# Attention scores made two banks at a time, and rows turned a step earlier, in a fused two-layer decoder

## The chip, the cores and the metric

The kernel runs on one core of a Trainium2 chip. The core has TensorE (PE: matmuls and transposes), VectorE (DVE), ScalarE (ACT), GpSimd (POOL) and SyncE (SP, which only issues DMAs here), each with its own queue of instructions; they meet through semaphores. The metric is the device time of one execution in microseconds (us), lower is better; the number given is the median of several runs.

## The reference

Sixteen tiles of 128 rows with 256 features go through two decoder layers. Each layer is attention, cross-attention and a mixture of experts, each behind a layer norm and with a residual:

```
x = x + linear_attention(layernorm(x))          # layer 0, 32 heads, ReLU features
x = x + cross_attention(layernorm(x), ctx)      # layer 0: the stage "xa"
x = x + top-2 of 8 experts(layernorm(x))
x = x + causal_attention(layernorm(x))          # layer 1: the stage "sa"
x = x + attention_over_heads(layernorm(x), ctx)
x = x + top-6 of 40 experts(layernorm(x))

def softmax_attention(q, k, v):                 # per tile of 128 rows, 16 heads of 16 features
    scores = einsum('bhqd,bhkd->bhqk', q, k) / sqrt(16)      # sa: masked to the lower triangle
    return einsum('bhqk,bhkd->bhqd', softmax(scores), v) @ Wo + bo
```

Only the stages xa and sa are changed. Both are made by one function, `softmax_attention`, called once with `pre="xa"` (keys and values from the context) and once with `pre="sa"` (keys and values from x, a causal mask, and the expert rows of the layer before gathered and added in passing).

## The kernel before, in words

A sequence is one tile of 128 rows, so attention never leaves a tile. The 16 tiles are taken in 4 groups (`i`) of 4 tiles (`t`); two tiles in a row are a pair (`h = t // 2`), and the layer norm, the transposes of the normed rows into `xnT` (`turn` on TensorE, `turned` on ScalarE) and the projections to queries, keys and values are done for a pair at once, all through one PSUM bank `mx`. So a project, a copy out by another engine and the next project alternate on that bank.

The order of the work is written by hand, engine by engine, in the function `body` of each engine. One step of `body` is one tile `t`. It finishes tile `t` and starts tile `t+1`. I call the step of a pair's first tile step A (`first` is true) and that of its second tile step B; the first tile of the next pair is called the next pair's tile.

The scores of one tile are 16 heads x 128 x 128 numbers, in four PSUM banks `sc0` to `sc3` of four heads each. Then, for one tile: TensorE makes the scores (`score`), VectorE takes the maximum of each bank (`largest`, into `nm`), ScalarE takes the exponentials of each bank in four instructions (`exponentials`, into `p` with sums `z`), VectorE inverts the sums of two banks at a time (`inverse`, into `rz`), GpSimd multiplies bank by bank (`scale`, back into `p`), TensorE transposes each bank (`turn_p`, into `tp`, two PSUM banks in turns), VectorE copies banks 0 to 2 and ScalarE bank 3 to `pT` (`copied`), TensorE multiplies by the values (`weigh`, into `py`), ScalarE copies (`y_turned`), TensorE applies Wo (`output`), and VectorE adds to `xs` (`resid`). Exponentials of a bank of tile `t+1` overwrite `p` of that bank, so they wait until the transposes of tile `t` for that bank are done.

The kernel before makes all four banks of scores at once: `score(i, t + 1)` is the first thing of a step and waits until all exponentials of tile `t` are done. Each matmul of a score uses 32 of the 128 rows of the PE array (`tile_position=(32 * b, 0)`), bank b in row group b. The transposes of the next pair's rows (`turn`) come in step A, right after the scores. In sa, GpSimd also issues four gathers (`gather`) in step B between the small operations of the layer norm (`pair_rstd`) and `scale`, and VectorE adds gathered rows (`combined`) in step A.

## Time and profile before

| | |
|---|---|
| median of 3 runs | 1579.19 us (1578.23 to 1579.78) |
| the profiled execution: its time, its span | 1580.72 us, 1579.0 us |
| mean granted TensorE clock | 0.845 |
| busy, share of the span | PE 68%, DVE 54%, ACT 42%, POOL 45% |
| stage xa, from its first scores to its last residual | 153 to 315 us |
| stage sa, the same | 702 to 883 us |

The profile is of one execution. An engine's busy time is the union of its instructions; PE's is modelled at the ends of matmuls, so starts of matmuls are the better guide. The rows below carry start and length of instructions in us from the start of the span; what stands in brackets is the engine's idle time just before and what ended it. PE matmuls of float32 with 256 columns are recorded as two passes, and a row `x16` is 16 such passes.

### The profile page before, as it was taken

How to read it: one execution, taken by the hardware profiler on the slowest of the kernel's cores; microseconds unless marked ns; L12 is line 12 of the kernel's file. 1: busy time of each engine (PE TensorE's matmuls, PEld its weight loads, DVE VectorE, ACT ScalarE, POOL GpSimd, SP SyncE). 2: the span in 40 equal slices, each digit the busy share in tenths (PEclk: the TensorE clock that was granted, in tenths of full speed). 3: DMA queues.
4: the chain of work that ended last, by engine and by line, in shares of the span. 5: the costliest groups of instructions: out<-in, count | busy, mean ns of one | idle time of the engine just before them, and what ended most of it. 6: DMA issues, size and time to landing. Idle time of an engine off the chain costs nothing. (4 is left out here: it accounts for less than half of the span.)

```text
span 1579.0 us, 28960 instructions
## 1 busy us (share of the span) xinstructions
PE 1076.1 (68%) x8711; PEld 818.0 (52%) x8712; DVE 850.8 (54%) x2060; ACT 666.0 (42%) x2342; POOL 704.7 (45%) x837
## 2 busy tenths in 40 slices
PE   4785888764699999837888548886211108888840
PEld 2553666552588898725666336665211106666630
DVE  1534676563465555427886636654477713447652
ACT  1221777620345454415666247765022204444420
POOL 2774555416686000036774425433077750026564
PEclk9899999955799999958999969997655559999975
DMA  8225133102343111030000236650154424567743
GB/s 284 73 83 165 61 120 120 61 1 87 114 141 106 53 50 43 34 92 28 27 27 1 68 59 115 107 95 17 54 179 149 157 85 150 160 178 231 220 146 101
DMA packets 129756, 159.44 MB, mean 101 GB/s; under 512 B 13648, under 2 KB 106126, under 8 KB 129664
## 3 DMA queue, kind: packets, MB, share of 16 engines
q1 hardware_dynamic: 114816, 119.68, 26.9%
q0 software_dynamic: 14848, 38.59, 7.8%
q8 instruction: 51, 0.84, 0.2%
q14 instruction: 41, 0.34, 0.1%
HBM read 88.72 MB, written 72.88 MB: 102 GB/s over the span
## 5 line engine op out<-in xcount | busy, mean ns | idle before, releaser
L2103 POOL DMA_INDIRECT se_got<-back,m_place x96 | 98.9, 1031 | 156.1 <-DMA back<-se_yr 123.5
L1862 POOL DMA_INDIRECT sent<-rt_n_xn,m_place x96 | 103.3, 1076 | 53.5 <-issue 28.0
L1065 ACT ACTIVATE ha_p<-ha_sc,ha_nm 128x128 f32<-128x128 f32 x256 | 92.1, 411 | 70.0 <-PE ha_tp L1163 49.2
L924 POOL TENSOR_TENSOR ha_p<-ha_p,ha_rz 128x512 f32<-128x512 f32 x64 | 65.3, 1041 | 114.5 <-DVE ha_rz L959 114.5
L445 POOL DMA_INDIRECT sa_got<-back_rows,place x32 | 32.9, 1027 | 179.2 <-POOLq L32 170.5
L1649 DVE TENSOR_TENSOR gb_hb<-gb_ph,sp_b 128x512 f32<-128x512 f32 x92 | 63.6, 692 | 89.9 <-PE gb_ph L1733 88.0
L608 ACT ACTIVATE sa_p<-sa_sc,sa_nm 128x128 f32<-128x128 f32 x256 | 91.1, 392 | 37.4 <-DVE sa_nm L489 33.8
L608 ACT ACTIVATE xa_p<-xa_sc,xa_nm 128x128 f32<-128x128 f32 x256 | 91.1, 393 | 26.9 <-PE xa_tp L693 15.5
L1733 PE MATMUL gb_ph<-gb_xh,sp_wh 128*128 128x256 bf16 x368 | 101.5, 276 | 0.7 <-issue 0.7
L1733 PE MATMUL gb_ph<-gb_xl,sp_wh 128*128 128x256 bf16 x368 | 101.5, 276 | 0.0
L1733 PE MATMUL gb_ph<-gb_xh,sp_wl 128*128 128x256 bf16 x368 | 101.5, 276 | 0.0
L436 POOL TENSOR_TENSOR xa_p<-xa_p,xa_rz 128x512 f32<-128x512 f32 x64 | 65.1, 1044 | 66.7 <-DVE xa_rz L493 66.7
L436 POOL TENSOR_TENSOR sa_p<-sa_p,sa_rz 128x512 f32<-128x512 f32 x64 | 67.1, 1071 | 50.8 <-DVE sa_rz L493 50.7
L1683 ACT ACTIVATE gb_hf<-gb_hb 128x512 f32<-128x512 f32 x92 | 57.8, 629 | 75.5 <-DVE gb_hb L1649 75.5
L2169 ACT ACTIVATE se_yr<-se_py 128x512 f32<-128x512 f32 x64 | 38.2, 597 | 110.0 <-PE se_py L2228 110.0
L2115 DVE TENSOR_TENSOR se_hf<-se_sg,se_pg 128x256 f32<-128x256 f32 x64 | 26.9, 422 | 90.0 <-ACT se_sg L2159 89.6
L1653 DVE TENSOR_TENSOR gb_hl<-gb_hf,gb_hh 128x512 bf16<-128x512 f32 x92 | 73.1, 794 | 0.6 <-ACT gb_hh L1685 0.6
L2208 PE MATMUL se_pg<-m_wh,se_xh 128*128 x256 | 70.6, 276 | 1.3 <-DVE se_xl L2111 0.7
L1747 PE MATMUL gb_py<-sp_wh,gb_hh 128*128 x368 | 70.3, 273 | 0.3 <-DVE gb_hl L1653 0.3
L1747 PE MATMUL gb_py<-sp_wl,gb_hh 128*128 x368 | 70.2, 273 | 0.0
L1747 PE MATMUL gb_py<-sp_wh,gb_hl 128*128 x368 | 70.2, 273 | 0.0
L2208 PE MATMUL se_pg<-m_wh,se_xl 128*128 x256 | 70.1, 274 | 0.0
(397 smaller groups left out, 3329.6 us busy)
## 6 DMA issues: line engine op xcount, KB each, us to landing
sent<-sp_zero SPq DMA_DIRECT2D x8, 2048.0 KB, 8.0
se_xr<-sent SPq DMA_DIRECT2D x64, 256.0 KB, 3.1
back<-se_yr SPq DMA_DIRECT2D x64, 256.0 KB, 3.3
rt_stage<-in_L_ffn_w SPq DMA_DIRECT2D x32, 384.0 KB, 3.9
sp_stage<-in_L_ffn_w SPq DMA_DIRECT2D x32, 256.0 KB, 2.7
sp_stage<-in_L_ffn_w POOLq DMA_DIRECT2D x32, 256.0 KB, 3.0
sent_rows<-sp_zero SPq DMA_DIRECT2D x1, 5888.0 KB, 19.2
gb_xr<-sent_rows SPq DMA_DIRECT2D x23, 256.0 KB, 2.8
```

Source lines behind the costliest of these rows:

```text
L436: pool.tensor_tensor(p[:, b], p[:, b], rz[:, b, :].unsqueeze(2).to_broadcast([P, 4, P]), ALU.mult).then_inc(S["scaled"], 1)
L608: op = act.activation(p[:, b, j, :], sc[b][:, j, :], ACT.Exp, bias=nm[:, b, j:j + 1], accum_out=z[:, b, j:j + 1])
L924: pool.tensor_tensor(p[:, b], p[:, b], rz[:, b, :].unsqueeze(2).to_broadcast([P, 4, P]), ALU.mult).then_inc(S["scaled"], 1)
L1065: op = act.activation(p[:, b, j, :], sc[b][:, j, :], ACT.Exp, bias=nm[:, b, j:j + 1], accum_out=z[:, b, j:j + 1])
L1649: dve.tensor_tensor(hb[:, u % 2], ph[u % 4][:], b1, ALU.add).then_inc(S["biased"], 1)
L1653: dve.tensor_tensor(hl[:, u % 4], hf[:, u % 2], hh[:, u % 4], ALU.subtract).then_inc(S["lo"], 1)
L1683: act.activation(hf[:, u % 2], hb[:, u % 2], ACT.Gelu_apprx_tanh)
L1733: op = pe.matmul(ph[u % 4][:, j, :], W[w][:, bass.ds(e * 2, 1), at:at + P].rearrange("p a n -> p (a n)"), x[:, m % 4, kc, :], start=(n == ...
L1747: op = pe.matmul(py[m % 2][:, a * C:(a + 1) * C], h[:, u % 4, j, a * P:(a + 1) * P], W[w][:, bass.ds(e * 2 + 1, 1), at:at + C].rearrange(" ...
L1862: pool.indirect_dma_start(out=M["sent"], out_offset=bass.IndirectOffsetOnAxis(ap=M["place"][:, g * TG + t, c:c + 1], axis=0), in_=Bs[g % 2 ...
L2103: pool.indirect_dma_start(out=got[:, t, c, :], out_offset=None, in_=M["back"][0:2 * done[g] * P, :], in_offset=bass.IndirectOffsetOnAxis(a ...
L2208: op = pe.matmul(pg[m % 2][:, a, :], x[:, m % 2, kc, a, :], part(w, es[2 * m + a], kc * C), start=(n == 0), stop=(n == 3 * KC - 1))
```

## The change

Scores are made in two calls per tile, `score(i, t, 0)` for banks 0 and 1 and `score(i, t, 1)` for banks 2 and 3, each with its own semaphore count. The call for banks 2 and 3 of tile `t+1` stands inside step `t`; the call for banks 0 and 1 stands one step earlier still, in step `t-1`, and waits only for the exponentials of banks 0 and 1 of the tile before. The matmuls themselves are the same in number and shape. VectorE's `largest` for banks 0 and 1 goes with it to the end of the earlier step. `turn` and `turned` of the next pair's rows move from step A to the end of the step B before it; the queries' projection is split into two halves around `weigh`; `pair_apply`, `values`, `copied` and `inverse` on VectorE stand in a new order; `y_turned` stands after bank 2 in both steps. GpSimd's program is unchanged.

```diff
         def _(dve):
             def largest(i, t, b):
-                dve.wait_ge(S["scored"], i * TG + t + 1)
+                dve.wait_ge(S["scored"], i * 2 * TG + 2 * t + b // 2 + 1)
 ...
             def body(i, last):
-                for t, h, first, follows, more, ahead in steps(last):
+                for t, h, first, follows, second, more, ahead in steps(last):
+                    copied(i, t, 0)
+                    copied(i, t, 1)
                     if not first and ahead:
                         pair_stats(dve, S, B, xs, i, h + 2)
-                    for b in range(BY_ACT):
-                        if follows:
-                            largest(i, t + 1, b)
-                        copied(i, t, b)
+                    if follows:
+                        largest(i, t + 1, 2)
                     if first and more:
                         keys(i, h + 1)
+                        copied(i, t, 2)
                     if follows:
                         largest(i, t + 1, 3)
+                    if not first or not more:
+                        copied(i, t, 2)
+                    if follows:
                         inverse(i, t + 1, 0)
+                    if not first and ahead:
+                        pair_apply(dve, S, B, xs, i, h + 2)
                     if first and ahead:
                         combined(i, h + 2)
+                    if not first and second:
+                        largest(i, t + 2, 0)
+                        largest(i, t + 2, 1)
                     if not first and more:
                         values(i, h + 1)
-                    if not first and ahead:
-                        pair_apply(dve, S, B, xs, i, h + 2)
                     if follows:
                         inverse(i, t + 1, 1)
                     resid(i, t)
+                    if first and second:
+                        largest(i, t + 2, 0)
+                        largest(i, t + 2, 1)
 ...
             def body(i, last):                      # ScalarE
-                    if first and more:
-                        turned(i, h + 1)
                     for b in range(U):
 ...
-                        if b == (3 if first else 2):
+                        if b == 2:
                             y_turned(i, t)
                     if first and more:
                         queries(i, h + 1)
+                    if not first and ahead:
+                        turned(i, h + 2)
 ...
-            def score(i, t):
+            def score(i, t, c):
                 h = t // HT % 2
                 if t >= 1:
-                    pe.wait_ge(S["exped"], i * UG + U * t)
+                    pe.wait_ge(S["exped"], i * UG + U * (t - 1) + 2 * c + 2)
+                two = (2 * c, 2 * c + 1)
 ...
             def body(i, last):                      # TensorE
-                    if not first and more:
-                        pe.wait_ge(S["mx_act"], i * 4 + 2 * h + 4)
-                    if follows:
-                        score(i, t + 1)
-                    if first and more:
-                        pe.wait_ge(S["mx_dve"], i * 4 + 2 * h + 2)
-                        turn(i, h + 1)
                     turn_p(i, t, (0, 1))
                     if first and more:
                         pe.wait_ge(S["mx_act"], i * 4 + 2 * h + 3)
                         keys(i, h + 1, (0,))
                     if not first and more:
+                        pe.wait_ge(S["mx_act"], i * 4 + 2 * h + 4)
                         values(0, (0,))
-                    turn_p(i, t, (2, 3))
+                    if follows:
+                        score(i, t + 1, 1)
                     if first and more:
                         keys(i, h + 1, (1,))
                     if not first and more:
                         values(0, (1,))
+                    turn_p(i, t, (2, 3))
+                    if first and more:
+                        pe.wait_ge(S["mx_dve"], i * 4 + 2 * h + 3)
+                        project("wq", xnT, S["q_full"], (0,))
+                    if not first and more:
+                        values(1)
+                    if not first and second:
+                        score(i, t + 2, 0)
                     weigh(i, t)
                     if first and more:
-                        pe.wait_ge(S["mx_dve"], i * 4 + 2 * h + 3)
-                        project("wq", xnT, S["q_full"])
-                    if not first and more:
-                        values(1)
+                        project("wq", xnT, S["q_full"], (1,))
+                    if not first and ahead:
+                        pe.wait_ge(S["mx_dve"], i * 4 + 2 * h + 4)
+                        turn(i, h + 2)
                     output(i, t)
+                    if first and second:
+                        pe.wait_ge(S["mx_act"], i * 4 + 2 * h + 4)
+                        score(i, t + 2, 0)
```

TensorE in step A of xa, from the first half of the keys' projection on, in the kernel before (`xa_tp` are transposes of p, `xa_py` after them is `weigh`, `w_L_xattn_Wq` the queries, `w_L_xattn_Wo` the output):

```order
L656 MATMUL xa_mx<-xa_cT,w_L_xattn_Wk 128x256 x2
L689 REGISTER_ALU
L691 REGISTER_ALU
L693 MATMUL xa_tp<-ident,xa_p 128x128 x4
L691 REGISTER_ALU
L693 MATMUL xa_tp<-ident,xa_p 128x128 x4
L656 MATMUL xa_mx<-xa_cT,w_L_xattn_Wk 128x256 x2
L701 REGISTER_ALU
L706 MATMUL xa_py<-xa_pT,xa_vp 32x128 x16
L656 MATMUL xa_mx<-xa_xnT,w_L_xattn_Wq 128x256 x4
L713 MATMUL xa_py<-w_L_xattn_Wo,xa_yT 128x256 x2
```

The same place in the changed kernel:

```order
L672 MATMUL xa_mx<-xa_cT,w_L_xattn_Wk 128x256 x2
L691 REGISTER_ALU
L699 MATMUL xa_sc<-xa_kk,xa_qT 128x256 x4
L672 MATMUL xa_mx<-xa_cT,w_L_xattn_Wk 128x256 x2
L706 REGISTER_ALU
L708 REGISTER_ALU
L710 MATMUL xa_tp<-ident,xa_p 128x128 x4
L708 REGISTER_ALU
L710 MATMUL xa_tp<-ident,xa_p 128x128 x4
L672 MATMUL xa_mx<-xa_xnT,w_L_xattn_Wq 128x256 x2
L718 REGISTER_ALU
L723 MATMUL xa_py<-xa_pT,xa_vp 32x128 x16
```

Four score matmuls now stand between the two halves of the keys, the second two banks of transposes come after both halves, and the first half of the queries stands ahead of `weigh`, right behind those transposes.

VectorE in step B of xa, in the kernel before (`xa_nm` is a maximum, `xa_vp` the values copied out, `xa_n_xn` the norm applied to the next pair's rows):

```order
L489 TENSOR_REDUCE xa_nm<-xa_sc 128x4
L492 REGISTER_ALU
L493 RECIPROCAL xa_rz<-xa_z 128x8
L508 TENSOR_TENSOR xa_vp<-xa_mx,w_L_xattn_bv 128x16x16 x2
L334 REGISTER_ALU
L336 TENSOR_SCALAR xa_n_xn<-xs,xa_n_mv,xa_n_rs 128x256 x2
L492 REGISTER_ALU
L493 RECIPROCAL xa_rz<-xa_z 128x8
L520 ISA
L520 TENSOR_TENSOR xs<-xs,xa_py 128x256
```

The same place in the changed kernel:

```order
L491 TENSOR_REDUCE xa_nm<-xa_sc 128x4 x2
L516 REGISTER_ALU
L517 COPY xa_pT<-xa_tp 128x512
L494 REGISTER_ALU
L495 RECIPROCAL xa_rz<-xa_z 128x8
L334 REGISTER_ALU
L336 TENSOR_SCALAR xa_n_xn<-xs,xa_n_mv,xa_n_rs 128x256 x2
L490 REGISTER_ALU
L491 TENSOR_REDUCE xa_nm<-xa_sc 128x4 x2
L510 TENSOR_TENSOR xa_vp<-xa_mx,w_L_xattn_bv 128x16x16 x2
L494 REGISTER_ALU
L495 RECIPROCAL xa_rz<-xa_z 128x8
```

The norm is applied right behind the first reciprocal instead of behind the values, and two maxima of a later tile now stand ahead of the values.

## Rows read from the trace of the kernel before

**Rows 1.** Busy time by engine, one pair of xa, one of sa (columns in first row).

```profile
core 0: us, PE busy (x) PEld busy (x) DVE busy (x) ACT busy (x) POOL busy (x), PEclk, DMA share, GB/s
201.37:220.74 19.37, 17.05 (x166) 12.45 (x165) 13.49 (x32) 14.27 (x71) 10.39 (x12) 1.00 0.36 122
762.04:783.11 21.07, 18.84 (x174) 13.15 (x173) 18.05 (x37) 14.27 (x71) 14.81 (x17) 1.00 0.08 25
```

**Rows 2.** Timeline, PE: start and length of scores, first and last of six periods.

```profile
173.28 0.93 PE L682 MATMUL xa_sc<-xa_kk,xa_qT 32*128 32x256 f32 x12
...
289.55 1.15 PE L682 MATMUL xa_sc<-xa_kk,xa_qT 32*128 32x256 f32 x16
...
730.59 1.03 PE L678 MATMUL sa_sc<-sa_mask,identb 128*128 128x512 bf16 x4
...
856.97 1.03 PE L678 MATMUL sa_sc<-sa_mask,identb 128*128 128x512 bf16 x4
857.93 0.93 PE L682 MATMUL sa_sc<-sa_kk,sa_qT 32*128 32x256 f32 x12
```

**Rows 3.** Waits in xa and in sa: total us, times, longest.

```profile
ACT xa_p L608 <- PE xa_tp L693: 15.5, 6, 2.6
...
ACT sa_p L608 <- DVE sa_nm L489: 33.8, 16, 3.5
```

**Rows 4.** Timeline, PE, step A of a pair in xa.

```profile
201.38 1.15 PE L682 MATMUL xa_sc<-xa_kk,xa_qT 32*128 32x256 f32 x16
202.45 0.66 PE L650 MATMUL xa_mx<-ident,xa_n_xn 128*128 128x128 f32 x4
202.94 1.04 PE L693 MATMUL xa_tp<-ident,xa_p 128*128 128x128 f32 x8
203.87 1.13 PE L656 MATMUL xa_mx<-xa_cT,w_L_xattn_Wk 128*128 128x256 f32 x4
204.84 1.34 PE L693 MATMUL xa_tp<-ident,xa_p 128*128 128x128 f32 x8
...
207.18 1.08 PE L706 MATMUL xa_py<-xa_pT,xa_vp 128*32 128x128 f32 x32
208.55 1.99 PE L656 MATMUL xa_mx<-xa_xnT,w_L_xattn_Wq 128*128 128x256 f32 x8 [0.29 <-DVE xa_kk L499]
```

**Rows 5.** Timeline, ACT, the end of the same step.

```profile
209.12 0.37 ACT L608 ACTIVATE xa_p<-xa_sc,xa_nm 128x128 f32<-128x128 f32 x1 [0.69 <-DVE xa_nm L489]
...
210.51 0.39 ACT L618 ACTIVATE xa_yT<-xa_py 128x256 f32<-128x256 f32 x1
210.77 0.86 ACT L600 ACTIVATE xa_qT<-xa_mx,xa_bq 128x256 f32<-128x256 f32 x2
```

**Rows 6.** Timeline, DVE, around the same step.

```profile
200.57 0.76 DVE L508 TENSOR_TENSOR xa_vp<-xa_mx,w_L_xattn_bv 128x256 f32<-128x256 f32 x2 [2.06 <-PE xa_mx L668]
201.25 0.73 DVE L336 TENSOR_SCALAR xa_n_xn<-xs,xa_n_mv,xa_n_rs 128x256 f32 x2
201.89 0.20 DVE L493 RECIPROCAL xa_rz<-xa_z 128x8 f32<-128x8 f32 x1
202.00 0.37 DVE L520 TENSOR_TENSOR xs<-xs,xa_py 128x256 f32 x1
...
204.19 0.68 DVE L489 TENSOR_REDUCE xa_nm<-xa_sc 128x4 f32<-128x512 f32 x1
204.79 0.68 DVE L515 COPY xa_pT<-xa_tp 128x512 f32<-128x512 f32 x1
...
207.09 1.41 DVE L499 SCALAR_TENSOR_TENSOR xa_kk<-xa_mx,w_L_xattn_bk,evenodd 128x512 f32<-128x512 f32 x2 [0.42 <-PE xa_mx L656]
...
212.58 0.74 DVE L326 BATCH_NORM_STATS2 xa_n_st<-xs 128x6 f32 x2
...
213.53 0.66 DVE L489 TENSOR_REDUCE xa_nm<-xa_sc 128x4 f32<-128x512 f32 x1
```

**Rows 7.** Timeline, DVE and POOL, where the norm meets GpSimd's scaling.

```profile
161.38 1.13 DVE L336 TENSOR_SCALAR xa_n_xn<-xs,xa_n_mv,xa_n_rs 128x256 f32<-128x256 f32 x1
...
161.20 2.20 POOL L436 TENSOR_TENSOR xa_p<-xa_p,xa_rz 128x512 f32<-128x512 f32 x2 [0.25 <-DVE xa_rz L493]
```

**Rows 8.** Timeline, POOL, one step B of sa.

```profile
775.51 0.20 POOL L342 TENSOR_TENSOR sa_n_ve<-sa_n_mv,eps 128x2 f32<-128x2 f32 x1
...
781.77 2.04 POOL L436 TENSOR_TENSOR sa_p<-sa_p,sa_rz 128x512 f32<-128x512 f32 x2
```

More of the change, by code:

```diff
@@ L406, in steps @@
                 h = t // HT
-                yield t, h, t % HT == 0, t + 1 < TG or not last, h == 0 or not last, not last
+                yield t, h, t % HT == 0, t + 1 < TG or not last, t + 2 < TG or not last, h == 0 or not last, not last
         if loads:
@@ L467, in body @@
             def body(i, last):
-                for t, h, first, follows, more, ahead in steps(last):
+                for t, h, first, follows, _, more, ahead in steps(last):
                     if first and more:
@@ L563, in _ @@
             pair_apply(dve, S, B, xs, 0, 1)
+            for b in range(2):
+                largest(0, 1, b)
             def body(i, last):
-                for t, h, first, follows, more, ahead in steps(last):
+                for t, h, first, follows, second, more, ahead in steps(last):
+                    copied(i, t, 0)
+                    copied(i, t, 1)
                     if not first and ahead:
                         pair_stats(dve, S, B, xs, i, h + 2)
-                    for b in range(BY_ACT):
-                        if follows:
-                            largest(i, t + 1, b)
-                        copied(i, t, b)
+                    if follows:
+                        largest(i, t + 1, 2)
                     if first and more:
                         keys(i, h + 1)
+                        copied(i, t, 2)
                     if follows:
                         largest(i, t + 1, 3)
+                    if not first or not more:
+                        copied(i, t, 2)
+                    if follows:
                         inverse(i, t + 1, 0)
+                    if not first and ahead:
+                        pair_apply(dve, S, B, xs, i, h + 2)
                     if first and ahead:
                         combined(i, h + 2)
+                    if not first and second:
+                        largest(i, t + 2, 0)
+                        largest(i, t + 2, 1)
                     if not first and more:
                         values(i, h + 1)
-                    if not first and ahead:
-                        pair_apply(dve, S, B, xs, i, h + 2)
                     if follows:
@@ L626, in _ @@
                 exponentials(0, 0, b)
+            turned(0, 1)
             def body(i, last):
-                for t, h, first, follows, more, ahead in steps(last):
-                    if first and more:
-                        turned(i, h + 1)
+                for t, h, first, follows, _, more, ahead in steps(last):
                     for b in range(U):
@@ L670, in values @@
                     op.then_inc(S["v_full"], 1)
-            def score(i, t):
+            def score(i, t, c):
                 h = t // HT % 2
                 if t >= 1:
-                    pe.wait_ge(S["exped"], i * UG + U * t)
+                    pe.wait_ge(S["exped"], i * UG + U * (t - 1) + 2 * c + 2)
+                two = (2 * c, 2 * c + 1)
                 if causal:
-                    for b in range(U):
+                    for b in two:
                         pe.matmul(sc[b][:], K["identb"][:], mask[:], start=True, stop=True)
-                for c in range(KC):
-                    for b in range(U):
+                for k in range(KC):
+                    for b in two:
                         r = slice(32 * b, 32 * b + 32)
-                        op = pe.matmul(sc[b][:, 2 * c:2 * c + 2, :], qT[h][r, c, t % HT * P:(t % HT + 1) * P],
-                                       kk[h][r, c, :, t % HT, :], start=not causal, stop=True,
+                        op = pe.matmul(sc[b][:, 2 * k:2 * k + 2, :], qT[h][r, k, t % HT * P:(t % HT + 1) * P],
+                                       kk[h][r, k, :, t % HT, :], start=not causal, stop=True,
                                        tile_position=(32 * b, 0), skip_group_check=causal)
@@ L728, in _ @@
                 pe.wait_ge(S["mx_act"], 2)
-                score(0, 0)
+                score(0, 0, 0)
+                score(0, 0, 1)
             else:
@@ L736, in _ @@
                 pe.wait_ge(S["mx_act"], 2)
-                score(0, 0)
+                score(0, 0, 0)
+                score(0, 0, 1)
                 for t in range(HT):
                     values(t)
+                pe.wait_ge(S["mx_dve"], 2)
+            turn(0, 1)
+            score(0, 1, 0)
             def body(i, last):
-                for t, h, first, follows, more, ahead in steps(last):
-                    if not first and more:
-                        pe.wait_ge(S["mx_act"], i * 4 + 2 * h + 4)
-                    if follows:
-                        score(i, t + 1)
-                    if first and more:
-                        pe.wait_ge(S["mx_dve"], i * 4 + 2 * h + 2)
-                        turn(i, h + 1)
+                for t, h, first, follows, second, more, ahead in steps(last):
                     turn_p(i, t, (0, 1))
```

## The prediction, made before the changed kernel was run

> **What bounds the kernel now.** I read the engines' busy time by stage first, then the starts of the scores, then the waits, then the timeline of one pair. Only xa and sa can change. In both, the trace repeats itself pair by pair. From the scores of the second pair's first tile to those of the last pair's there are six equal periods: (289.55 - 173.28) / 6 = 19.38 us in xa, (856.97 - 730.59) / 6 = 21.06 us in sa [rows 2]. So the question is what one period becomes, six times in each stage, plus the ends. The granted clock is 1.00 in the pairs [rows 1], so the durations below can be added up.
>
> No engine is full: in a pair of xa PE is busy 17.05 of 19.37 us, ACT 14.27, DVE 13.49, POOL 10.39; in sa PE 18.84 of 21.07, DVE 18.05 [rows 1]. ScalarE loses its time where it waits for a new tile's scores or maxima, and in xa for the transposes behind those scores: 2.6 us at a time, 33.8 us in all in sa [rows 3]. The change aims there: banks 0 and 1 ready before ScalarE needs them. But PE has only about 2.3 us per pair to spare.
>
> **PE's price of a half.** A full tile's score occupies PE for 202.45 - 201.38 = 1.07 us: 16 passes in four row groups at once, so four passes one behind another [rows 4]. A projection half, four passes over the whole array, takes 204.84 - 203.87 = 0.97 us [rows 4]. A half score has only two row groups at work, but each still makes its four passes in turn, so I take 1.07 us for a half too: a tile's scores cost 2.14, a pair's 2.14 us more. The other bound is half of the row, 0.54 us, if matmuls and not passes in a row group set the pace; the 0.97 us of a four-pass row is much the nearer, so I take 1.07.
>
> The Trainium skill, "TensorEngine Tiling (Array Packing)", Theoretical Speedup, gives up to fourfold speed for operands of at most 32 rows, by independent tiles side by side. Read with two tiles in use it is twofold, and a half costs a whole score; read as a gain of each small matmul it would be 0.54 us, and the total some 13 us lower. The trace has only the fourfold case.
>
> Other slots, from start to the next start: two banks of transposes 0.93, `turn` 0.49 [rows 4]; `weigh` and `output` about 1.0 each (the rows' 1.08, and four passes like a projection half). On VectorE a maximum or a copy passes on after 0.60, the two values after 0.68 (0.76 to the end), the norm's two after 0.64 (0.73 to the end), a reciprocal after 0.11, the statistics after 0.95, the keys end after 1.41 [rows 6]. From a bank's first exponential to the next operation on ScalarE is 1.39 us; a copy of y passes on after 0.26 to 0.28; the queries' copy is 0.86 [rows 5]. A handover costs about 0.05.
>
> **One pair of xa, walked through.** Zero is where PE begins the transposes of step A. Transposes to 0.93, first half of keys 1.90, scores of banks 2 and 3 2.97, second half of keys 3.94 (its result is out at 4.10), transposes of banks 2 and 3 4.87. The next thing on PE is the first half of the queries, which needs VectorE's copy of the keys: 4.15 + 1.41 = 5.56. PE stalls 0.7 us; behind it wait `weigh`, `output` and all scores. Queries' half to 6.6, `weigh` ends 7.65. ScalarE's y stands ahead of bank 3, and bank 3 now waits for y: bank 3 begins 7.98, queries' copy 9.35 to 10.21. PE's second half of the queries and `output` are done at 9.55; the next pair's banks 0 and 1 need that copy: second stall 0.7, scores 10.27 to 11.34, result 11.42.
>
> From 11.47 VectorE is the chain: two maxima, two copies, statistics, two maxima, a copy, a reciprocal, the norm, two maxima: 4 x 0.60 + 0.95 + 3 x 0.60 + 0.11 + 0.64 + 2 x 0.60 = 7.10, then values to 19.33. PE has long done the values' projection (about 16.3), the scores of banks 0 and 1 of the tile after (17.3) and `weigh` (18.3), and waits for `mx` to be free: third stall, 1.1 us. `turn` 19.4 to 19.9, `output` to 20.85, where the next step A begins. So the waits of the kernel before are exchanged for three new ones, 2.5 us in all, beside 2.14 us more of work.
>
> The norm adds one thing. It now stands right behind the reciprocal that starts GpSimd's scaling. At the only place in xa where the trace has that neighbourhood, its second instruction takes 1.13 us instead of half of the usual 0.73 pair, while scaling runs [rows 7]; elsewhere in xa it stands clear of the scaling [rows 6]. So + 0.73 us on the chain: the period is 21.6, + 2.2. Bounds of this term: 0 if the norm wins both times, 2.0 if it waits for two scalings (2.20 us for both [rows 7]). Six periods give 13.3. In the first pair the scores of tile 1 now wait for norm (162.5 [rows 7]) and `turn`: step A begins 162.6 + 0.49 + 1.07 = 164.2, and the next scores 10.27 later at 174.5, against 173.28 [rows 2]: + 1.2. The last pair has neither statistics, norm nor `turn`, and one early score: I walk it to within 0.1 us of before. xa: + 14.5.
>
> **One pair of sa.** A half has two mask matmuls more, half of 857.93 - 856.97 = 0.96 [rows 2], so 1.55 in all (the masks' number does not change). The same walk: keys out at 4.6, copied 6.06, `weigh` ends 8.2, queries copied 10.73, scores of the next pair 10.79 to 12.36. VectorE: two maxima and two copies, so the statistics only begin at 14.9 and end 15.9. In the kernel before they began right behind the residual. Behind the statistics on GpSimd's queue stand the norm's two operations, four gathers and only then the scaling: 781.77 - 775.51 = 6.26 us [rows 8]. So scaling begins 22.3 and the second bank is ready at 24.3; the PE transposes for which it is needed could have begun at 23.0 (`turn` 21.5, `output` 23.0 by the walk as in xa). Before, these gathers hid beside the exponentials. The keys start 24.85 - 0.93 = 23.9 us after those of the pair before: + 2.85. Of the six periods five have gathers; the sixth has 23.0, + 1.9; the norm's 0.73 is hidden there, since the maxima behind it wait for scores until 19.5. Sum 16.2, and 1.5 for the opening pair (by the 1.2 of xa and its masks). sa: + 17.7. Bounds: if gathers pass on faster than now, 11.4 + 1.5 = 12.9; if the two-bank wait grows by the spread of a handover or two per step, 22.
>
> The Trainium skill, "SBUF — State Buffer", Who interferes with whom, says that a `tensor_scalar` of VectorE in its two-port mode and GpSimd exclude each other for a whole instruction, and that such an instruction also starves GpSimd's descriptor writing. By it the norm, now inside the gathers' 5 us in sa, would hold them up by up to its 0.73 us, 4 us in all; no row here has the two side by side.
>
> **The sum.** 14.5 + 17.7 = 32 us. What else moved costs nothing: ScalarE's `turned` stands behind the exponentials and is done before the keys need it; the context's load has more time than before; other stages only shift. The profiled execution took 1580.72 us, 1.5 above the median; 1580.7 + 32.2 = 1612.9 there, and 1611.4 as a median.
>
> **Rivals.**
> (1) The walk holds but a half score costs 0.54 us: two halves lie on each period's chain, 12 x 1.07 = 13 us less, so + 19: 1598. For it only that matmuls are half as many; against it that same row groups carry the same passes. 0.13.
> (2) The walk holds and misses something: two more switches per tile between matmuls of 32 rows and of 128, more waits in DVE's queue, the norm held up by two scalings (+ 1.3 x 6 more), gathers held up by the norm (+ 4). About + 45: 1624. 0.12.
> (3) Faster: ScalarE's waits really bounded the pair, and PE's three new stalls vanish because y, the queries' copy and `mx` arrive in time. Then PE's own work is the floor: its slots in a pair of xa add up to 2.14 + 0.49 + 4 x 0.93 + 6 x 0.97 + 4 x 1.0 = 16.2 before and 18.3 after, against 19.4; in sa, with 2 x 0.96 of masks, 18.1 and 20.2 against 21.06. That is - 1.05 and - 0.85, about - 11 in all: 1568. The point from which it decides: the three stalls together under 1.0 us instead of 2.5 in xa, above all the one ahead of `turn`. For it, ScalarE's 33.8 us of waits; against it that each duration on that chain is a measured one. 0.07.
> (4) The change does not do what it says: ScalarE is held up by PE's later transposes as much as it gains from early maxima, and PE's extra work falls in its idle time: 1579. 0.03.
>
> **How the numbers follow.** The forecast has 0.65, with its own range 1603 to 1620 (0.7 us per period and stage either way). Leaving out 2 in 10: below, rival 3 and 4 (0.10) and a little of rival 1; above, the far half of rival 2. So 1592 to 1626. What cannot be told from no change is about 0.2%, 3.2 us. Slower: 0.65 + 0.13 + 0.12 = 0.90; same 0.02; faster 0.08.
>
> **What would show it.** In the changed kernel's timeline: a half score taking 1.0 to 1.1 us from its start to the next matmul; periods of 21.6 in xa and 23.9 in sa; PE waiting for the copied keys ahead of the queries, for the queries' copy ahead of the next pair's scores, and over 1 us for the copied values ahead of `turn`; the norm's second instruction at over 1 us in xa; in sa PE's transposes in step A waiting for GpSimd; ScalarE's waits for maxima gone and replaced by waits for transposes and for `weigh`. A period below 19.4 in xa would make the whole argument wrong; a half score of 0.6 us only its size; a sa period of 23.0 the gathers' part.

## The result, and the profile of the changed kernel

The changed kernel takes 1615.9 us (median of 4, 1609.5 to 1619.1), the kernel before 1579.5 (median of 4). The ratio is 1.022, interval 1.020 to 1.025: 36 us slower, where 32 were forecast. The profiled execution is the slowest of the four: 1619.1 us, span 1617.4, against 1579.0 before.

The page's head for the changed kernel (busy us, share of the span, instructions):

```profile
span 1617.4 us, 29022 instructions
PE 1106.1 (68%) x8711; PEld 840.7 (52%) x8712; DVE 850.3 (53%) x2060; ACT 671.8 (42%) x2342; POOL 705.0 (44%) x837
```

PE has 30 us more of busy time than before, with the same 8711 matmul records, and ScalarE 6 us more; the others do what they did, in more time. By stretches of the changed kernel (the columns are those of [rows 1]), the opening pair of xa, one steady pair of xa and one of sa:

```profile
156.20:180.40 24.20, 14.62 (x104) 10.64 (x104) 11.78 (x26) 13.76 (x70) 9.02 (x11) 0.79 0.13 46
180.44:201.98 21.54, 18.41 (x165) 13.77 (x165) 14.30 (x31) 14.70 (x71) 10.55 (x13) 1.00 0.33 112
757.11:781.08 23.97, 20.69 (x174) 14.36 (x173) 16.87 (x36) 14.66 (x71) 14.80 (x17) 1.00 0.08 23
```

The periods are 21.54 and 23.97 us; in [rows 1] they were 19.37 and 21.07. One pair of xa on TensorE (start, length, and in brackets the idle time before and what ended it):

```profile
180.44 1.13 PE L699 MATMUL xa_sc<-xa_kk,xa_qT 32*128 32x256 f32 x8 [0.79 <-ACT xa_qT L615]
181.51 1.09 PE L710 MATMUL xa_tp<-ident,xa_p 128*128 128x128 f32 x8
...
186.40 1.13 PE L699 MATMUL xa_sc<-xa_kk,xa_qT 32*128 32x256 f32 x8
187.46 1.08 PE L723 MATMUL xa_py<-xa_pT,xa_vp 128*32 128x128 f32 x32
190.25 0.65 PE L666 MATMUL xa_mx<-ident,xa_n_xn 128*128 128x128 f32 x4 [1.71 <-DVE xa_vp L510]
190.73 1.03 PE L730 MATMUL xa_py<-w_L_xattn_Wo,xa_yT 128*128 128x256 f32 x4
191.60 1.04 PE L710 MATMUL xa_tp<-ident,xa_p 128*128 128x128 f32 x8
...
197.13 1.13 PE L672 MATMUL xa_mx<-xa_xnT,w_L_xattn_Wq 128*128 128x256 f32 x4 [0.63 <-DVE xa_kk L501]
...
201.98 1.13 PE L699 MATMUL xa_sc<-xa_kk,xa_qT 32*128 32x256 f32 x8 [0.79 <-ACT xa_qT L615]
```

Two things are to be seen. A half score of 8 passes is as long as a whole of 16 was: 1.13 us against 1.15, and 1.07 to the next start in both [rows 4]. And there are three stalls: for the copied keys ahead of the queries, for the queries' copy ahead of the next pair's scores, and the longest for the copied values ahead of `turn`. VectorE ahead of that one:

```profile
186.74 0.19 DVE L495 RECIPROCAL xa_rz<-xa_z 128x8 f32<-128x8 f32 x1
186.84 1.41 DVE L336 TENSOR_SCALAR xa_n_xn<-xs,xa_n_mv,xa_n_rs 128x256 f32 x2
188.18 1.27 DVE L491 TENSOR_REDUCE xa_nm<-xa_sc 128x4 f32<-128x512 f32 x2
189.38 0.74 DVE L510 TENSOR_TENSOR xa_vp<-xa_mx,w_L_xattn_bv 128x256 f32<-128x256 f32 x2
```

The norm takes 1.41 us instead of 0.73 [rows 6]: GpSimd's scaling (`scale`) has started beside it. In sa, GpSimd's queue and TensorE's next step A:

```profile
762.98 1.09 POOL L447 DMA_INDIRECT sa_got<-back_rows,place  x1 [0.19 <-issue]
...
766.99 1.00 POOL L447 DMA_INDIRECT sa_got<-back_rows,place  x1 [0.30 <-issue]
768.02 2.04 POOL L438 TENSOR_TENSOR sa_p<-sa_p,sa_rz 128x512 f32<-128x512 f32 x2
...
769.12 0.66 PE L710 MATMUL sa_tp<-ident,sa_p 128*128 128x128 f32 x4 [0.42 <-POOL sa_p L438]
770.12 0.66 PE L710 MATMUL sa_tp<-ident,sa_p 128*128 128x128 f32 x4 [0.34 <-POOL sa_p L438]
```

The scaling starts as soon as the last gather is issued, and TensorE waits for both of its banks. ScalarE gained what the change was for, and lost more elsewhere. Its waits over six pairs of xa and six of sa (us in all, times, longest), first in the kernel before:

```profile
ACT xa_p L608 <- PE xa_tp L693: 15.5, 6, 2.6
...
ACT xa_p L608 <- DVE xa_nm L489: 4.2, 6, 0.7
...
ACT sa_p L608 <- DVE sa_nm L489: 23.3, 12, 3.2
```

And in the changed kernel:

```profile
ACT xa_p L623 <- DVE xa_nm L491: 12.2, 6, 2.0
ACT xa_yT L633 <- PE xa_py L723: 10.7, 12, 1.0
ACT xa_pT L629 <- PE xa_tp L710: 10.4, 12, 1.4
...
ACT xa_p L623 <- PE xa_tp L710: 5.6, 6, 1.9
...
ACT sa_pT L629 <- PE sa_tp L710: 18.3, 12, 2.4
ACT sa_p L623 <- DVE sa_nm L491: 15.4, 6, 2.6
...
ACT sa_p L623 <- PE sa_tp L710: 7.7, 6, 1.4
```

Waits for maxima fell in sa, from 23.3 us in 12 to 15.4 in 6, one to a pair instead of two; in xa they rose, from 4.2 to 12.2. With the waits for the transposes of p and for the next pair's turned rows, whose copy stood ahead of the exponentials too (10.9 us in xa, 17.4 in sa), ScalarE waited 30.6 us in xa and 40.7 in sa ahead of exponentials; now it is 17.8 and 23.1. In their place stand waits for transposes to copy, for `weigh` (13.3 us in sa) and, in xa, for `turn` (3.7 us), 24.8 us in all in xa and 31.6 in sa. The sum over all of them rose, from 30.6 to 42.6 us in xa and from 40.7 to 54.7 in sa.

Where the 38 us of the two profiled spans lie, from one residual of a pair's first tile to the next: six periods of xa 130.6 us against 116.2, six of sa 142.0 against 125.8, the opening of xa (first scores to first residual) 23.6 against 20.3, that of sa 33.5 against 29.0; the ends are 0.6 us longer in xa and unchanged in sa. The rest of the program took 0.8 us less.

### The profile page after: what moved, and what is told of

Its sections match the earlier page's. It is cut to its first block and busy times, and to the rows that moved or that the text cites. A ratio compares the mean times of both kernels' runs of the same rounds, so it can differ in the third digit from the quotient of the medians.

```text
span 1617.4 us, 29022 instructions
## 1 busy us (share of the span) xinstructions
PE 1106.1 (68%) x8711; PEld 840.7 (52%) x8712; DVE 850.3 (53%) x2060; ACT 671.8 (42%) x2342; POOL 705.0 (44%) x837
## 5 line engine op out<-in xcount | busy, mean ns | idle before, releaser
L623 ACT ACTIVATE sa_p<-sa_sc,sa_nm 128x128 f32<-128x128 f32 x256 | 90.2, 376 | 33.6 <-DVE sa_nm L491 20.5
L2143 DVE TENSOR_TENSOR se_hf<-se_sg,se_pg 128x256 f32<-128x256 f32 x64 | 26.9, 421 | 88.4 <-ACT se_sg L2187 88.4
L2236 PE MATMUL se_pg<-m_wl,se_xh 128*128 x256 | 70.3, 275 | 0.0
```

Source lines behind the costliest of these rows:

```text
L623: op = act.activation(p[:, b, j, :], sc[b][:, j, :], ACT.Exp, bias=nm[:, b, j:j + 1], accum_out=z[:, b, j:j + 1])
L2236: op = pe.matmul(pg[m % 2][:, a, :], x[:, m % 2, kc, a, :], part(w, es[2 * m + a], kc * C), start=(n == 0), stop=(n == 3 * KC - 1))
```

## The experiments

Each run was compared with the kernel before on the same chip (1576.9 to 1577.0 us there). The changed kernel itself was not run there again, so what a run takes off it is read from the differences to the kernel before: 36.4 us for the changed kernel. "Changed kernel" below is the one of the diff above; periods are read from residual to residual of a pair's first tile.

**The split alone.** The kernel before; in `score` the loops run over two banks, twice, and each half counts up its own semaphore:

```diff
-                for c in range(KC):
-                    for b in range(U):
+                for two in ((0, 1), (2, 3)):
 ...
+                    for c in range(KC):
+                        for b in two:
```

> The kernel before, with each tile's scores made as banks 0 and 1 and then banks 2 and 3, back to back at the old place, each half with its own semaphore count; nothing else is moved. Theory A (TensorE's passes: a half costs as much as a whole, about 1.07 us): scores take about 2.2 us instead of 1.15, the period of a pair grows from 19.4 to about 21.5 us in xa and from 21.1 to about 23 in sa, in all about 28 us slower, 1605 to 1609. Theory B (the new order's waits are the loss, and the extra passes lie in TensorE's idle time of 2.3 us per pair): under 8 us slower.

Measured: 1593.4 us, ratio 1.010 (1.009 to 1.012). The period in xa is 19.36, in sa 23.12. Theory A was wrong for xa and right for sa, theory B the other way round, and the 16.4 us more in all lie between the 28 of the one and the 8 of the other. One score in xa, and one in sa, on TensorE:

```profile
195.97 1.16 PE L683 MATMUL xa_sc<-xa_kk,xa_qT 32*128 32x256 f32 x16
...
755.28 1.13 PE L683 MATMUL sa_sc<-sa_kk,sa_qT 32*128 32x256 f32 x8
756.34 0.60 PE L679 MATMUL sa_sc<-sa_mask,identb 128*128 128x512 bf16 x2
756.88 1.13 PE L683 MATMUL sa_sc<-sa_kk,sa_qT 32*128 32x256 f32 x8
```

In xa the two halves stand next to each other in TensorE's queue, use other row groups, and run together: 16 passes in 1.16 us. In sa two masks over the whole array stand between them, and each half takes its own 1.13. So the split is free here where nothing stands between the halves; the doubled price belongs to what is put between.

**The halves apart.** The same kernel, with one bank of transposes between the halves in both stages:

```diff
-                        score(i, t + 1)
+                        score(i, t + 1, (0,))
 ...
-                    turn_p(i, t, (0, 1))
+                    turn_p(i, t, (0,))
+                    if follows:
+                        score(i, t + 1, (1,))
+                    turn_p(i, t, (1,))
```

> The kernel before, with the scores split into halves, the half of banks 2 and 3 one bank of transposes behind the other, so that matmuls over the whole array stand between the two. The run with both halves next to each other showed 16 passes in 1.16 us and an unchanged period of 19.36 us in xa, but 23.12 in sa, where mask matmuls stand between. Theory (two halves share the array when they are neighbours and cost 1.07 us each when they are not): a half has 8 passes and takes 1.13 us, the period in xa rises from 19.37 to 21.0 to 21.5, sa stays near 23. Rival (the 2 us in sa come from the masks or from VectorE, not from the halves being apart): xa stays at 19.4 to 19.8.

Measured: 1596.4 us, ratio 1.014 (1.011 to 1.016); xa 20.11, sa 22.25. The price per half is as the theory has it:

```profile
207.99 1.13 PE L683 MATMUL xa_sc<-xa_kk,xa_qT 32*128 32x256 f32 x8
209.05 0.66 PE L650 MATMUL xa_mx<-ident,xa_n_xn 128*128 128x128 f32 x4
209.54 0.60 PE L694 MATMUL xa_tp<-ident,xa_p 128*128 128x128 f32 x4
210.07 1.13 PE L683 MATMUL xa_sc<-xa_kk,xa_qT 32*128 32x256 f32 x8
```

But the period in xa rose by only 0.74 us, where I had expected 1.6 or more and the rival at most 0.4: of 2.14 us of extra passes per pair, two thirds fell into TensorE's idle time. That ScalarE and VectorE still set much of the pace in the old order is how I read it; no run isolates it. The passes alone do not make 2.17 us in xa. In sa the period is even 0.87 us under that of the run before, which I had not expected; there the transposes of the first bank no longer stand behind the second half, but I have not tried whether that is the reason.

**The norm ahead of the reciprocal.** The changed kernel, with this on VectorE:

```diff
+                    if not first and ahead:
+                        pair_apply(dve, S, B, xs, i, h + 2)
                     if follows:
                         inverse(i, t + 1, 0)
-                    if not first and ahead:
-                        pair_apply(dve, S, B, xs, i, h + 2)
```

> The changed kernel, with the norm's application on VectorE put ahead of the reciprocal instead of behind it, so that GpSimd's scaling cannot have started. Theory (the norm meets the scaling and loses 0.7 us on the chain to turn): both norm instructions take 0.73 us together instead of 1.41, the period in xa falls from 21.54 to about 20.8 us, sa stays at 23.97; about 4.5 us less than the changed kernel. Rival (the chain to turn is not what sets the period in xa): norm 0.73 us, period within 0.1 of 21.54.

Measured: 1608.3 us, ratio 1.021 (1.019 to 1.024), 31.4 us above the kernel before instead of 36.4; xa 20.95, sa 23.97. VectorE in step B of xa:

```profile
204.87 0.73 DVE L336 TENSOR_SCALAR xa_n_xn<-xs,xa_n_mv,xa_n_rs 128x256 f32 x2
205.52 0.20 DVE L495 RECIPROCAL xa_rz<-xa_z 128x8 f32<-128x8 f32 x1
205.72 1.29 DVE L491 TENSOR_REDUCE xa_nm<-xa_sc 128x4 f32<-128x512 f32 x2
206.92 0.74 DVE L510 TENSOR_TENSOR xa_vp<-xa_mx,w_L_xattn_bv 128x256 f32<-128x256 f32 x2
```

The norm is back at 0.73 us, and 0.59 of the 0.68 arrive in the period; nothing changes in sa. The rest is lost because the maxima now wait for TensorE's half score (its end is at 205.66), a limit behind the one removed.

**The statistics in step A.** The changed kernel, with `pair_stats(i, h + 2)` moved from behind `copied(i, t, 1)` in step B to behind `resid` in step A.

> The changed kernel, with the statistics of the next pair but one taken at the end of step A on VectorE, where it waits for the scores anyway, instead of behind two maxima and two copies in step B. Theory (statistics on VectorE's chain cost 0.95 us; in sa the gathers behind them cost about 1 us more): period in xa from 21.54 to about 20.6, in sa from 23.97 to about 22.0, and GpSimd's first scaling in sa no longer later than TensorE; in all about 16 us less than the changed kernel, about 1599. Rival (the gathers do not hold sa): sa only falls by the 0.95 to 23.0, in all 11 us less.

Measured: 1601.1 us, ratio 1.015 (1.013 to 1.017); xa 20.94, sa 22.77. In xa it meets the same limit as the run before. In sa the period falls by 1.20 us, which is neither the theory's 1.97 nor the rival's 0.95: the gathers start about 3 us after the next pair's masks in place of 6.4 (756.58 to 762.98), and their scaling is done 1.8 us before TensorE asks for it, but TensorE's `turn` still waits 1.12 us for the copied values (until 851.97), as in the changed kernel, and the period does not reach the 22.0 of my walk.

**Rows turned in step A again.** The changed kernel, with TensorE's `turn(i, h + 1)` at the head of step A (as is its wait for the values), `turned` on ScalarE ahead of the exponentials, and neither at the end of step B.

> The changed kernel, with one part undone: the next pair's rows are turned in step A again (TensorE's turn first thing in step A, ScalarE's copy ahead of the exponentials), so output no longer stands behind turn. Theory (the stall of TensorE ahead of turn, 1.4 to 1.7 us per pair, is what puts output and the next step A late in xa; with output first only turn itself waits): period in xa from 21.54 to about 20.6 us; in sa, where step A waits for GpSimd behind the gathers, within 0.2 of 23.97; 5 to 7 us less in all. Rival (ScalarE's copy behind turn is the chain, wherever turn stands): period in xa within 0.3 of 21.54.

Measured: 1609.3 us, ratio 1.021 (1.019 to 1.023); xa 20.81, sa 23.96. TensorE at the border of two pairs:

```profile
209.17 1.13 PE L729 MATMUL xa_py<-w_L_xattn_Wo,xa_yT 128*128 128x256 f32 x4 [0.51 <-ACT xa_yT L633]
210.38 0.65 PE L665 MATMUL xa_mx<-ident,xa_n_xn 128*128 128x128 f32 x4
```

`output` no longer waits behind `turn`, and 0.73 us of the period are back, of 0.94 expected; in all the run is 4.2 us nearer to the kernel before, where 5 to 7 were expected. "Rows turned one step ahead" is thus a loss of its own in xa, since a wait for VectorE stands ahead of work that was ready. In sa, where GpSimd's scaling comes last, it does not matter.

**Three edits of VectorE's order.** The changed kernel with the norm ahead of the reciprocal, the statistics in step A, and `values` ahead of `largest(i, t + 2, 0)` and `largest(i, t + 2, 1)` in step B.

> The changed kernel, with VectorE's chain to turn shortened at three places: statistics in step A, norm ahead of the reciprocal, values ahead of the two maxima of the tile after. Theory (with the statistics or the norm alone xa stopped at 20.94, since the two maxima wait for TensorE's half score and the values stand behind them): copied values no longer hold turn, TensorE is at work nearly throughout, period in xa about 20.1, in sa about 21.9, in all about 25 us less than the changed kernel, 1590; still not below the kernel before, since a pair of xa then has 18.3 us of TensorE's own work and about 1.4 of two stalls in step A. Rival (ScalarE's chain through y and bank 3 sets 20.9): xa stays at 20.9 and only sa falls.

Measured: 1590.1 us, ratio 1.010 (1.007 to 1.012); xa 20.15, sa 21.91. One period of xa, columns as in [rows 1]:

```profile
196.25:216.41 20.16, 18.75 (x165) 13.83 (x165) 13.87 (x32) 14.45 (x71) 10.38 (x13) 1.00 0.35 117
```

TensorE is busy 18.75 of 20.16 us. Its first two stalls in a pair are as before (0.78 and 0.63 us), the third, ahead of `turn`, is gone. The three edits took 1.39 us off xa and 2.06 off sa, as walked; what is left above the kernel before in xa, 0.78 us, is about what the halves apart cost in the old order (0.74). That the two are the same thing is not shown: the order is another. The 0.73 us of the run before do not add to the 1.39, since both remove the wait ahead of `turn`.

**TensorE kept at work in the openings.** The changed kernel, with transposes that nobody reads ahead of the first `turn` of the opening:

```diff
+            for _ in range(56 if ctx_dram is not None else 24):
+                pe.transpose(tp[0][:, 0, :], K["ident"][:], K["ident"][:])
 ...
             turn(0, 1)
             score(0, 1, 0)
```

> The changed kernel, with transposes that nobody reads on TensorE between the first tile's scores (in sa, values) and the first turn of the pair ahead: 56 in xa, 24 in sa. They fill its wait for the norm. Theory (in the opening pair TensorE runs at half its clock after that wait, and this is most of the 2.9 us in xa and 3.9 in sa by which the openings were under-estimated): in xa the first half score takes about 1.1 us instead of 2.08 and the opening from the first scores to the next pair's first half score shrinks from 24.2 to about 21.5 us; in sa, where the clock is low before, by 0 to 3 us. In all 3 to 6 us less. Rival (the openings are longer by waits that have nothing to do with the clock): no change, or longer by the added transposes.

Measured: 1611.0 us, ratio 1.022 (1.020 to 1.024). That is 34.1 us above the kernel before instead of 36.4; the two intervals overlap, so the 3 to 6 us that were expected in all are not shown. The trace does show what happens in the opening of xa, the changed kernel first: TensorE's timeline, then its windows (columns as in [rows 1]), of which the last is a later stretch of xa that the next section comes to:

```profile
165.58 1.11 PE L666 MATMUL xa_mx<-ident,xa_n_xn 128*128 128x128 f32 x4 [8.12 <-DVE xa_n_xn L336]
166.62 2.08 PE L699 MATMUL xa_sc<-xa_kk,xa_qT 32*128 32x256 f32 x8
168.63 1.97 PE L710 MATMUL xa_tp<-ident,xa_p 128*128 128x128 f32 x8
...
166.60:172.00 5.40, 5.40 (x23) 4.04 (x22) 2.58 (x4) 2.81 (x14) 1.18 (x2) 0.55 0.00 0
...
297.00:303.00 6.00, 5.09 (x22) 4.24 (x24) 2.69 (x7) 3.10 (x17) 3.41 (x4) 0.72 0.94 325
```

And with the transposes:

```profile
166.22 0.66 PE L666 MATMUL xa_mx<-ident,xa_n_xn 128*128 128x128 f32 x4 [1.86 <-DVE xa_n_xn L336]
166.81 1.13 PE L699 MATMUL xa_sc<-xa_kk,xa_qT 32*128 32x256 f32 x8
...
166.20:171.90 5.70, 5.68 (x38) 4.22 (x39) 3.17 (x5) 3.50 (x17) 2.23 (x3) 1.00 0.00 0
```

After 8.12 us of idle time TensorE starts at the lower of its two clocks (0.55 granted over 5.4 us) and the half score takes 2.08 us instead of 1.13; with the wait filled it is at the upper one (1.00). From the first scores to the first residual the opening of xa takes 20.8 us instead of 23.6, and in the four other runs of the new order without the transposes it took 23.3 to 23.8. That is shown for xa. The lower clock is nothing new there. The kernel before has it in the same place, after a wait almost as long:

```profile
160.94 2.09 PE L682 MATMUL xa_sc<-xa_kk,xa_qT 32*128 32x256 f32 x16 [6.55 <-ACT xa_p L608]
```

What is new is how long it lasts: matmuls are slow for about 3.5 us before (to 164.4) and for about 6 us now (165.6 to 171.5).

For sa no run isolates the filled wait: this run's opening took 28.4 us instead of 33.5, but so did that of the run with the norm ahead (28.4), which had no such transposes. But the openings of sa go with the granted clock over them. The kernel before took 29.0 us at 0.74 and the changed kernel 33.5 at 0.67. At about 0.8, in other executions, it is 26.9 and 27.2 (masks alone and split alone, below and above; 0.81 both) against 28.4 (norm ahead; 0.82). The clock there differs from one execution to the next. That fits the spread of the changed kernel's four runs, 10 us, whose slowest had a mean granted clock of 0.844 and whose fastest 0.851.

**A version with undivided scores.** What the change was after, less between the last exponential and the next first maximum, without the halves. The kernel before, but the four mask matmuls of sa are issued a step ahead, each once ScalarE has left its bank; on VectorE the norm goes ahead of `values` and the statistics behind the first maximum:

```diff
+            def masks(i, t, banks):
+                if not causal:
+                    return
+                for b in banks:
+                    if t >= 1:
+                        pe.wait_ge(S["exped"], i * UG + U * (t - 1) + b + 1)
+                    pe.matmul(sc[b][:], K["identb"][:], mask[:], start=True, stop=True)
 ...
                     weigh(i, t)
+                    if first and second:
+                        masks(i, t + 2, (0, 1))
 ...
+                    if second:
+                        masks(i, t + 2, (2,))
                     output(i, t)
+                    if second:
+                        masks(i, t + 2, (3,))
```

In step B the first two stand ahead of `weigh`; in sa `score` itself has neither masks nor a wait for exponentials any more.

> The kernel before with its undivided scores, but in sa the four mask matmuls of a tile's banks are issued one step ahead, bank by bank as ScalarE leaves them (two around weigh, one on either side of output), and on VectorE the norm stands ahead of the values, where it waits for TensorE anyway, and the statistics behind the first maximum. Theory (what the change was after, to have less between ScalarE's last exponential and the next tile's first maximum, can be had where TensorE's work does not grow): scores follow 0.96 us sooner in step A and about 0.6 in step B, period in sa from 21.06 to 19.5 to 20.2, xa within 0.3 of 19.37; 7 to 11 us faster than the kernel before, about 1568. Rival (VectorE, busy 18 of 21 us in sa, sets the period): sa stays at 20.7 or more, and the gain is under 3 us.

Measured: 1576.5 us, ratio 1.000 (0.998 to 1.002): no difference, and not the 7 to 11 us less that were expected. The period in sa fell to 20.35 to 20.58, but in xa, which has no masks, it rose to 19.83. So two more runs. The first keeps all this in sa alone:

> The kernel before with undivided scores; in sa the mask matmuls a step ahead, the norm ahead of the values and the statistics behind the first maximum, as in the run before it, but xa with VectorE's old order. Theory (the 0.45 us per pair that xa lost in that run come from the statistics standing ahead of the first copy): xa back at 19.37, sa stays at 20.35 to 20.6; 3 to 5 us faster than the kernel before on the same chip. Rival (the loss in xa has another cause): xa stays above 19.6 and the time does not differ from before.

Measured: 1574.1 us, ratio 0.9981 (0.9967 to 0.9995): 2.8 us faster than the kernel before, the only version here that beats it. The interval leaves out 1 by little, but the periods bear it out: xa is back at 19.37, sa at 20.34 to 20.58. The run undid two moves of VectorE in xa at once, and the trace of the run before it tells them apart: behind the statistics and the first copy TensorE waited 0.88 us for its next transposes (until 197.60) where it had waited 0.22, while the norm was followed by 0.52 us in which VectorE waited anyway. So the statistics ahead of the first copy were the loss in xa. The second moves the masks alone:

> The kernel before with nothing changed but the mask matmuls of sa issued a step ahead; VectorE's order is the old one in both stages. Theory (VectorE, 18 of 21 us busy, is what holds the first maximum once the masks are out of the way: residual, statistics, norm): period in sa between 20.6 and 21.0, first maximum in step B of sa right behind the statistics, xa 19.37; 1 to 3 us faster than the kernel before. Rival (the masks alone give the 0.6 us): sa at 20.3 to 20.5.

Measured: 1576.7 us, ratio 1.000 (0.998 to 1.001); sa 20.96 to 21.14, against 20.98 to 21.16 before, xa 19.35. The masks alone bring nothing there: with them out of the way the scores of one step end at 751.02 us of that run, but the first maximum starts at 751.57, right behind VectorE's residual and statistics. In the other step of the pair the scores end at 760.38 and the first maximum starts at 761.41, since the norm stands beside GpSimd's scaling and takes 2.45 us; with the norm ahead of the values it takes 0.71. Together with VectorE's order the masks bring 0.6 us per pair. Whether VectorE's order would do it without them was not run.

## Why the prediction was right, and where it was off

**The size of a half score** was right: 1.07 us from start to next start, taken from a projection's 0.97 in [rows 4]. The lower bound of 0.54, and with it the first rival, falls. The reason I gave, that each row group still makes its four passes, is borne out by the split alone, where the other half runs beside for nothing. I had read it as a price of the split; it is a price of what stands between the halves.

**The walk through a pair** held. xa: forecast 21.6, measured 21.54. sa: 23.9, measured 23.97. Six periods came to + 14.5 in xa (13.3 forecast) and + 16.2 in sa (16.2). The forecast stalls were 0.7, 0.7 and, with the norm's 0.73, 1.8 us; the trace has 0.63, 0.79 and 1.71. The three stand where the walk put them, and the runs that shorten VectorE's chain give the time back.

**The norm beside the scaling**: forecast + 0.73 in xa, from the one place in [rows 7]; the row now reads 1.41 against 0.73, and undoing it gave 0.59. In sa the kernel before already had this neighbourhood, in five pairs, which the prediction leaves out, and the change ended it: the norm takes 0.69 us there now, in place of

```profile
760.94 2.25 DVE L336 TENSOR_SCALAR sa_n_xn<-xs,sa_n_mv,sa_n_rs 128x256 f32 x2
```

Since the walk met the period of sa without counting it, I take it that nothing hung on it there; no run tests that.

**The gathers in sa**: forecast 23.9 with them and 23.0 without. TensorE's waits for the scaling behind them are in the rows above (0.42 and 0.34 us). The last period, which has no gathers, was 22.1, so without them the walk was 0.9 us too long. The kernel before was 0.6 us faster there too (20.5), so that of + 1.9 forecast for this period + 1.65 came.

**The norm beside the gathers.** By the Trainium skill ("SBUF — State Buffer", Who interferes with whom) a `tensor_scalar` in its two-port mode and GpSimd exclude each other, and such an instruction starves GpSimd's descriptor writing. With the first part the trace agrees as far as the norm beside the scaling takes 1.41 us instead of 0.73; in which mode it runs no run shows. Of the second it shows little: in the pairs of sa the norm lies over the end of the first gather's issue (762.98 to 764.07, the row above) and delays neither it, 1.09 us long as before, nor the next:

```profile
763.52 0.69 DVE L336 TENSOR_SCALAR sa_n_xn<-xs,sa_n_mv,sa_n_rs 128x256 f32 x2
...
764.38 1.01 POOL L447 DMA_INDIRECT sa_got<-back_rows,place  x1 [0.30 <-issue]
```

Only in the opening of sa, where the norm (736.72 to 737.46) had begun just before the gather, was the issue longer, by 0.13 us, and in two pairs of the version that took 1574.1 us by 0.17. So the 4 us that the prediction worked out for this did not come.

**The step that missed** is the openings. I put them at + 1.2 and + 1.5 us, from the first scores to the next pair's first scores, at durations of the upper clock; measured so, they are + 4.1 in xa (24.15 against 20.04 us) and + 5.4 in sa (33.62 against 28.23). (From first scores to first residual, as above, it is + 3.4 and + 4.5.) In xa I wrote `turn` 0.49 and the half score 1.07, and they took 1.04 and 2.0 us. I had taken these durations from the steady pairs, though the kernel before runs this very place at the lower clock (a whole score 2.09 us). With the wait filled the opening of xa, measured in the same way, is + 1.3 (21.36 us), the forecast. So in xa the missing 2.9 us are the clock, shown by the filled wait. In sa, openings at about the same granted clock (0.81 and 0.82) differ by 1.3 to 1.5 us to the first residual, the two profiled ones by 4.5. So some 3 of the missing 3.9 us go with the clock there; no run changed the clock alone, and the cause of the rest is open.

Another 1.4 us lie in one late period of xa (22.96 instead of 21.5), in which the granted clock was 0.72 at 297 to 303 us. It falls behind a wait of 1.71 us ahead of `turn` that every other pair has too, and the run with the transposes, with the same instructions there, stayed at 1.00 there (293 to 299 us of that run). I know of no cause for it. The end of sa came out 0.8 us below the forecast, and the parts of the program outside the two stages 0.8 below. With these the 32 become the 38 of the profiled execution; the medians lie 36 apart.

**A sign that did not come.** I had written that ScalarE's waits for maxima would be gone. In sa one to a pair is left, and in xa they are three times what they were (12.2 us against 4.2). The sum of the forecast does not rest on them.

**The rival that was nearest to misleading me** was the third: ScalarE's waits ahead of its exponentials did shrink, by 12.8 us in xa and 17.6 in sa, as the change means them to, and it was worth nothing. The condition I set, three stalls of under 1.0 us in all, was met by none of the runs. The best order found for the halves left TensorE 1.4 us of idle time per pair of xa and was still 0.78 us slower than before. That the first experiment's xa answer contradicted my theory shows that the sum per pair, right in total, hid a compound of two causes. About 1.4 of the 2.17 us in xa are VectorE's order, as the three edits show; the 0.78 left fit the 0.74 that the halves apart cost in the old order, but no run separates the passes from the other moves on TensorE and ScalarE.

## What to carry to other kernels

Splitting work that fills an array by row groups was free here only while the parts stayed neighbours in the queue; before one is moved, price each part at the length of the whole. Before work is moved ahead on an engine with a fixed order, list what waits behind each wait it brings along: here a 1.7 us wait for VectorE stood ahead of an output that was ready. And a walk through one period with measured durations told the steady state to 0.1 us, but not the openings, where the clock was another: durations are to be taken from the stretch that they are to describe.

## What the runs showed of the hardware that I had not expected

- Score matmuls of two calls, in other row groups and with their own semaphore counts, start 27 ns apart (195.968 and 195.995 us in the split alone) and run together: 16 passes in 1.16 us. With two masks, or a bank of transposes, over the whole array between them, two times 1.13 us.
- After 8.12 us of idle time TensorE ran at its lower clock (0.55 over 5.4 us), and with transposes in that wait at its upper one (1.00). After 6.55 us of it the kernel before ran at the lower one as well.
- The norm on VectorE lying over the end of GpSimd's issue of an indirect DMA cost neither of them anything (0.69 and 1.09 us), and begun just before it lengthened the issue by 0.13 us. Beside GpSimd's multiplication the same two instructions took 1.41 us in xa and, in the kernel before, 2.25 in sa.
